# Counting one-hots value by column: a histogram in rounds of four groups

### Which function is being tuned?

```python
edge_index = jnp.stack([src, dst])
h = jnp.maximum(_layernorm(x), 0.0)
x = x + L0(h, edge_index, edge_attr_8)      # 8 heads of 8
h = jnp.maximum(_layernorm(x), 0.0)
x = x + L1(h, edge_index)                   # project to 128, two attention layers of 4 heads, project to 64
return x

# L0: attention over the edges into a node
logits = sum(q[dst] * k[src], -1) * scale + attn_bias
attn = segment_softmax(logits, dst)
out = segment_sum(v[src] * attn, dst) @ Wo + bo

# L1: each of its two layers, rows = src, cols = dst
att = exp(clip(einsum('ehd,ehd->eh', q[rows], k[cols]), -10, 10))
agg = segment_sum(att / (segment_sum(att, rows)[rows] + 1e-8) * v[cols], rows)
embeds = layer_norm(agg + embeds)
```

### What was edited?

The 104 groups are taken in 26 rounds of four. Each one-hot tile is laid out value by column, so that the four columns of a group lie next to each other, and VectorE makes the one-hots of a whole round with one operation for the high digit and one for the low digit. ScalarE makes the low one-hots of the last group in two rounds of three, 17 groups instead of 34. One matmul per group multiplies all four high one-hots (128 stationary columns) with all four low one-hots (512 moving columns); its 128 x 512 sums in PSUM hold the counts of every pair of columns, of which only the pairs of equal columns belong to the histogram. These are taken out once at the end: a product with a 0/1 pattern, a sum over the four columns, and a matmul that adds four partitions each to a row of H. The constants for it are made at the start, by three more iotas on GpSimd and five more operations on VectorE. Three rounds of one-hots are held instead of four groups, in the buffer of the later gathers.

```diff
-AHEAD = 4
+AHEAD = 3
+ROUND = 4
+ROUNDS = NEG // ROUND
...
+        near16 = take(2, P, EG, dt=f16)
...
+        low16 = [take(ROUND, P, EG, dt=f16) for _ in range(AHEAD)]
+        high16 = [take(ROUND, HI, EG, dt=f16) for _ in range(AHEAD)]
+        iota_c = take(P, EG, dt=f16)
...
         def sort_vector(dve):
-            for g in range(NEG):
-                since(dve, s_ohu, g - AHEAD + 1)
-                done = highs(high16[:, g % AHEAD, :, :], g)
-                if g % 3 < 2:
-                    done = lows(low16[:, g % AHEAD, :, :], g)
+            for r in range(ROUNDS):
+                since(dve, s_ohu, r - AHEAD + 1)
+                own = ROUND - (r % 3 > 0)
+                for to, digit, many, width in ((high16, khi, ROUND, HI), (low16, klo, own, P)):
+                    at = slice(r * ROUND * EG, (r * ROUND + many) * EG)
+                    shape = [P, many, width, EG]
+                    done = nc.vector.tensor_tensor(
+                        to[r % AHEAD][:, 0:many, :, :],
+                        digit[:, at].rearrange("p (g c) -> p g c", c=EG).unsqueeze(2).to_broadcast(shape),
+                        iota_c[:, 0:width, :].unsqueeze(1).to_broadcast(shape), ALU.is_equal)
                 done.then_inc(s_oh, 1)
 
-            dve.wait_ge(s_ohu, NEG)
+            dve.wait_ge(s_ohu, ROUNDS)
+            vstep(nc.vector.tensor_tensor(pairs, PAIRS.rearrange("p (e c) -> p e c", c=EG),
+                                          same.unsqueeze(1).to_broadcast([P, P, EG]), ALU.mult))
+            nc.vector.tensor_reduce(paired, pairs, AX.X, ALU.add).then_inc(s_pairs, 1)
+            dve.wait_ge(s_paired, 1)
             vstep(nc.vector.tensor_copy(cnt, H))
...
         def sort_tensor(pe):
-            for g in range(NEG):
-                pe.wait_ge(s_oh, g + 1)
-                k = g // 3
-                if g % 3 == 2:
-                    pe.wait_ge(s_low, k + 1)
-                for j in range(EG):
-                    done = count(high16[:, g % AHEAD, j, :],
-                                 near16[:, k % 2, j, :] if g % 3 == 2 else low16[:, g % AHEAD, j, :])
+            for r in range(ROUNDS):
+                pe.wait_ge(s_oh, r + 1)
+                k = r - r // 3 - 1
+                for g in range(ROUND):
+                    low = low16[r % AHEAD][:, g, :, :]
+                    if r % 3 > 0 and g == ROUND - 1:
+                        pe.wait_ge(s_low, k + 1)
+                        low = near16[:, k % 2, :, :]
+                    done = nc.tensor.matmul(PAIRS, high16[r % AHEAD][:, g, :, :].rearrange("p h c -> p (h c)"),
+                                            low.rearrange("p e c -> p (e c)"), start=r + g == 0,
+                                            stop=r == ROUNDS - 1 and g == ROUND - 1)
                 done.then_inc(s_ohu, 1)
+            pe.wait_ge(s_pairs, 1)
+            pe.wait_ge(s_same, 1)
+            nc.tensor.matmul(H, gather4, paired, start=True, stop=True,
+                             skip_group_check=True).then_inc(s_paired, 1)
...
         def lows_scalar(act):
             act.wait_ge(s_key, 1)
-            for k in range(NEG // 3):
-                since(act, s_ohu, 3 * (k - 1))
+            turns = [r for r in range(ROUNDS) if r % 3 > 0]
+            for k, r in enumerate(turns):
+                if k >= 2:
+                    act.wait_ge(s_ohu, turns[k - 2] + 1)
                 for j in range(EG):
-                    c = (3 * k + 2) * EG + j
-                    done = nc.scalar.activation(near16[:, k % 2, j, :], iota16[:, :], ACT.Abs, scale=-1.0,
+                    c = (r * ROUND + ROUND - 1) * EG + j
+                    done = nc.scalar.activation(near16[:, k % 2, :, j], iota16[:, :], ACT.Abs, scale=-1.0,
                                                 bias=klo_f[:, c:c + 1])
```

More of the change, by code:

```diff
@@ L53 @@
 FIRST = [OWN[C - 1]] + OWN[:C - 1]
-assert (2 + AHEAD) * EG * P // 2 <= (NP - 1) * T
+assert AHEAD * ROUND * EG * (P + HI) // 2 + EG * P // 2 <= SLOTS * TG * 2 * DM and NEG % ROUND == 0
+assert EG & (EG - 1) == 0 and HI * EG == P and EG * P <= 512
 assert NB % CB == 1 and N % P and ENDS[-1] == NEG and NPAD - N < P
@@ L153, in build @@
         diag = take(2 * EG, P, dt=f16)
-        zeros16 = take(P, dt=f16)
         Hs = take(2, P + 3)[0:HI]
@@ L236, in build @@
         kv_near = kv_flat[:, 0:near].rearrange("p (a b c) -> p a b c", a=SLOTS, b=TG)
+        take = taker(kv_flat, 0)
+        low16 = [take(ROUND, P, EG, dt=f16) for _ in range(AHEAD)]
+        high16 = [take(ROUND, HI, EG, dt=f16) for _ in range(AHEAD)]
+        iota_c = take(P, EG, dt=f16)
         take = taker(kv_flat, near)
@@ L245, in build @@
         iota_t = chunks[:, NB * D0:NB * D0 + T]
+        take = taker(chunks, 0)
+        pairs, paired = take(P, EG), take(P)
+        same_i, same = take(EG, dt=i32), take(EG)
+        quarter_i, quarter, gather4 = take(1, dt=i32), take(1), take(HI)
         take = taker(chunks, 0)
@@ L269, in build @@
         s_oh = sem("s_oh")
+        s_same = sem("s_same")
+        s_pairs = sem("s_pairs")
+        s_paired = sem("s_paired")
         s_ohu = sem("s_ohu")
@@ L402, in build @@
         H = banks[0][0:HI, 0:P]
+        PAIRS = banks[1][:, 0:P * EG]
         KEYS = [banks[2 + n][:, 0:2 * P] for n in range(2)]
@@ L559, in sort_tensor @@
         def sort_tensor(pe):
-            nc.tensor.matmul(H, zeros16[:, 0:HI], zeros16, start=True, stop=True, skip_group_check=True)
             def count(high, low):
                 return nc.tensor.matmul(H, high, low, start=False, stop=True, skip_group_check=True)
-            for g in range(NEG):
-                pe.wait_ge(s_oh, g + 1)
-                k = g // 3
-                if g % 3 == 2:
-                    pe.wait_ge(s_low, k + 1)
-                for j in range(EG):
-                    done = count(high16[:, g % AHEAD, j, :],
-                                 near16[:, k % 2, j, :] if g % 3 == 2 else low16[:, g % AHEAD, j, :])
+            for r in range(ROUNDS):
[9 more added lines that the diff above has]
+                                            stop=r == ROUNDS - 1 and g == ROUND - 1)
                 done.then_inc(s_ohu, 1)
+            pe.wait_ge(s_pairs, 1)
+            pe.wait_ge(s_same, 1)
+            nc.tensor.matmul(H, gather4, paired, start=True, stop=True,
+                             skip_group_check=True).then_inc(s_paired, 1)
             pe.wait_ge(s_seed, 1)
@@ L580, in transposes @@
             def transposes(g, b):
-                pe.wait_ge(s_oh, NEG + g + 1)
+                pe.wait_ge(s_oh, ROUNDS + g + 1)
                 for j in range(EG):
@@ L804, in constants_gpsimd @@
             nc.gpsimd.iota(iota16[:, :], [[1, P]], base=0, channel_multiplier=0, **kw)
+            nc.gpsimd.iota(iota_c, [[1, P], [0, EG]], base=0, channel_multiplier=0, **kw)
+            nc.gpsimd.iota(same_i, [[1, EG]], base=P, channel_multiplier=-1)
+            nc.gpsimd.iota(quarter_i, [[1, 1]], base=0, channel_multiplier=1)
             nc.gpsimd.iota(iota_t, [[1, T]], base=0, channel_multiplier=0, **kw).then_inc(s_const, 1)
@@ L813, in constants_vector @@
             nc.vector.memset(ones16[:, :], 1.0)
-            nc.vector.memset(zeros16, 0.0)
             dve.wait_ge(s_const, 1)
@@ L822, in constants_vector @@
             dve.wait_ge(s_mask, 1)
+            vstep(nc.vector.tensor_scalar(same_i, same_i, EG - 1, None, ALU.bitwise_and))
+            nc.vector.tensor_scalar(same, same_i, 0, None, ALU.is_equal)
+            vstep(nc.vector.tensor_scalar(quarter_i, quarter_i, EG.bit_length() - 1, None, ALU.logical_shift_right))
+            vstep(nc.vector.tensor_copy(quarter, quarter_i))
+            nc.vector.tensor_scalar(gather4, iota[:, 0:HI], quarter, None, ALU.is_equal).then_inc(s_same, 1)
         def load_weights(sp):
```

### Where does the old version spend its time?

How to read it: one execution, slowest core, us unless ns; L and a number is a source line. 1 busy time by engine, 2 the same in 40 slices (tenths; PEclk the granted TensorE clock), 3 DMA queues, 4 the chain that set the end, 5 groups by cost and what they waited for, 6 DMA issues and landing times.

```text
span 2726.3 us, 37984 instructions
## 1 busy us (share of the span) xinstructions
PE 1983.6 (73%) x10636; PEld 1635.1 (60%) x10636; DVE 1748.4 (64%) x6142; ACT 1134.3 (42%) x3028; POOL 1729.9 (63%) x1769
## 2 busy tenths in 40 slices
PE   7788888851466667760996787888776877777775
PEld 5555555540343444440874777888774877777775
DVE  9777777781489887658984454454445545445454
ACT  8444444430055556541123444444443444444441
POOL 1477777776777777760001777777772777777772
PEclk9555555565578888775997777666777677777775
DMA  2000000012322223240002444444443444444432
GB/s 87 4 5 5 5 5 5 5 29 71 83 74 79 75 77 82 76 60 0 2 2 82 129 128 132 129 129 130 130 125 79 127 131 125 131 130 126 130 119 33
DMA packets 114113, 209.46 MB, mean 77 GB/s; under 512 B 46138, under 2 KB 57212, under 8 KB 113532
## 3 DMA queue, kind: packets, MB, share of 16 engines
q0 software_dynamic: 69632, 146.42, 19.7%
q1 hardware_dynamic: 44284, 60.61, 7.3%
HBM read 193.30 MB, written 13.60 MB: 76 GB/s over the span
## 4 chain that ended last, share of the span: by engine, by line
POOL 43%; PE 19%; issue 16%; DVE 15%; DMA 3%; ACT 3%; DVEq 0%; SPq 0%; POOLq 0%
POOL arena L1316 17%; POOL kv L922 12%; POOL kv L1316 12%; PE PS L606 5%; PE PS L1183 5%; DVE arena L445 2%; PE PS L583 2%; POOL sorted_d L664 2%; DVE arena L521 2%; DVE arena L515 1%; DMA kv<-kv_d,S 1%; ACT arena L618 1%; PE PS L603 1%; DVE arena L440 1%; PE PS L1419 1%
## 5 line engine op out<-in xcount | busy, mean ns | idle before, releaser
L1316 POOL DMA_INDIRECT arena<-kv_d,S x528 | 512.8, 971 | 160.9 <-issue 159.9
L1316 POOL DMA_INDIRECT kv<-kv_d,S x352 | 343.4, 976 | 331.4 <-DMA kv_d<-arena 224.7
L664 POOL DMA_INDIRECT sorted_d<-S,rows x416 | 415.0, 998 | 198.8 <-issue 170.3
L1419 PE MATMUL PS<-work,R 128*128 128x128 f32 x1760 | 519.7, 392 | 24.3 <-DVE work L1351 23.8
L1410 PE MATMUL PS<-arena,work 128*128 x1760 | 374.7, 379 | 220.8 <-DVE work L1335 208.2
L922 POOL DMA_INDIRECT kv<-kv_d,S x440 | 427.4, 971 | 147.1 <-issue 127.1
L1410 PEld LDWEIGHTS PS<-arena,work 128*128 128x128 f32 x1760 | 324.3, 275 | 232.1 <-issue 231.6
L1419 PEld LDWEIGHTS PS<-work,R 128*128 128x128 f32 x1760 | 373.3, 262 | 39.8 <-issue 39.2
L1421 PEld LDWEIGHTS PS<-wts,R 128*128 128x128 f32 x1760 | 367.1, 258 | 0.0
L760 PE MATMUL PS<-kv,work 128*128 128x440 f16 x832 | 221.5, 424 | 147.6 <-DVE work L738 146.6
L1392 ACT ACTIVATE wts<-red 128x16 f32<-128x16 f32 x220 | 47.5, 216 | 632.8 <-DVE red L1343 632.8
(11 more groups left out here) (266 smaller groups left out, 3160.8 us busy)
## 6 DMA issues: line engine op xcount, KB each, us to landing
work<-segT_d SPq DMA_DIRECT2D x165, 256.0 KB, 3.4
kv<-kv_d,S POOLq DMA_INDIRECT x792, 2.6
arena<-kv_d,S POOLq DMA_INDIRECT x528, 2.8
sorted_d<-S,rows POOLq DMA_INDIRECT x416
kv_d<-arena SPq DMA_DIRECT2D x12, 512.0 KB, 2.9
sorted_d<-S SPq DMA_DIRECT2D x1, 2200.0 KB, 7.7
S<-sorted_d SPq DMA_DIRECT2D x1, 2040.0 KB, 8.9
work<-in_edge_attr_dram SPq DMA_DIRECT2D x1, 1660.0 KB
```

The costliest lines, as they stand in the source:

```text
L664: gp.indirect_dma_start(out=sorted_d, out_offset=bass.IndirectOffsetOnAxis(ap=rows0[0:n, c:c + 1], axis=0), in_=S0[0:n, c, :], in_offset=N ...
L1316: gp.indirect_dma_start(out=ring[s][:, j, :], out_offset=None, in_=kv1_d[l], in_offset=bass.IndirectOffsetOnAxis(ap=S1[:, t, 1:2], axis=0) ...
L1419: nc.tensor.matmul(PS[:, ds(blocks[g % 3][j] * DM, DM)], R[:, s, j, :], vw[:, n % 3, j, :], start=False, stop=True, skip_group_check=True)
```

### How long did it take before?

| | |
|---|---|
| median of three runs | 2729.82 us |
| span of the profiled execution | 2726.3 us |
| TensorE busy | 1983.6 us (73%) |
| VectorE busy | 1748.4 us (64%) |
| ScalarE busy | 1134.3 us (42%) |
| GpSimd busy | 1729.9 us (63%) |
| the counting stage in the chain | 7.34 to 75.22 us |

### Did it help?

Change in run time: -0.98%.

The changed kernel took 2705.39 us, the median of four runs (2699.10 to 2706.81); the kernel before took 2729.92 us in the four beside them. The ratio is 0.9902, with a 95% interval of 0.9889 to 0.9916: 24.5 us faster.

What follows compares the result with a forecast made beforehand. ScalarE and VectorE were taken to bound the counting stage, which the sort awaits. From 7 us, VectorE's 38, some 4 for start and stall and about 2 at the end start the scan near 51 instead of 75: 2705 us, range 2697 to 2719.

Steps and rivals of the forecast that it cites:

- VectorE's price per element: Counting stage, one-hot writes: half the former 1.0 ns an element, making 38 us for VectorE's work instead of 67; chance 0.85.
- The gain passes on: Behind the counting stage: the chain is unchanged, so the scan's earlier start makes the kernel 24 us less.
- The prediction's sum: Counting stage: from 7 us, VectorE's 38 us, some 4 us for start and stall, about 2 us for the end.
- ScalarE's floor: Counting stage: ScalarE's share falls from 34 groups to 17, at 1.92 us each 33 us.
- VectorE's start price: Counting stage: about 0.17 us for each of VectorE's 52 instructions, beside the price of their elements.
- The stall: Counting stage, VectorE against GpSimd's copies: some 4 us with the start; one earlier operation was held 3.01 us.
- worst case: Element price stays 1.0 ns: 67 us, 3 us stall, 2 us end; stage 4 us longer, kernel 2734 us; slower 0.04.
- the 104 merged matmuls: TensorE in the counting stage: 104 matmuls of 512 columns take 30 us at the earlier rate.
- the scan: Scan of the counts, after the counting stage: starts near 51 us instead of 75.

### Why was the prediction right, and where its terms were off?

- **The main cause: VectorE's price per element halved.** The prediction took half the price, 0.5 ns instead of 1.0, as likeliest, because in the new layout all three operands run through adjacent 16-bit values. It was so: 0.50 ns an element in the changed kernel. With the old layout put back, everything else as changed, it was 1.04 ns, the counting stage ended at 75.35 us (before the change 75.22, after it 48.53), and the kernel took 2735.71 us where the kernel before took 2734.36, its median beside this run and the others below that put one part back. The Trainium skill, "VectorE: DVE Perf Modes", section "Mode 2×_1P", states two results a cycle for 16-bit operands with step one, and the trace agrees: 0.50 against 1.04 ns.
- **The gain passes on.** The prediction had all that follows the stage stay as it was. The stage ended 26.7 us earlier, and the scatters of the sort behind it start 26.7 us earlier and end 26.6 us earlier. The kernel's median fell by 24.5 us, to 2705.39 us.
- **The path was not the one predicted.** The prediction's sum ran over VectorE, with ScalarE's groups 5 us below it. In the changed kernel VectorE's one-hots were done at 45.15 us and ScalarE's last group at 46.14: ScalarE ends the stage.
- **ScalarE's floor was mis-sized.** The prediction put its 17 groups at the old 1.92 us each, 33 us. Stored at every fourth place, a group takes 2.10 us, 35.7 us in all, and ScalarE also waited 0.86 us and 1.68 us for TensorE. Both engines bound the stage, and its smaller share was needed: with 25 groups on ScalarE the stage ended at 63.98 us and the kernel took 2721.14 us.
- **VectorE's start price was over-estimated.** From the mean durations the prediction put 0.17 us (its two rows give 0.17 to 0.18) on each of 52 operations and so 38 us on VectorE's work. Means of operations that overlap hold more than they cost: with one operation per group of four columns instead of one per round, 139 more cost 9.4 us, 0.067 us each. At the pace of the 14 rounds before the stall the whole work is 33.9 us.
- **The stall was sized right.** VectorE loses time while GpSimd copies; the prediction allowed some 4 us for this and the start together. The 14 rounds before took 18.29 us for 31,232 elements; at that pace the last 12 (26,624 elements) would have taken 15.6 us, and they took 19.30: 3.7 us more.
- **Its worst case was a little too dark.** For an element price that stays at 1.0 ns the prediction had the stage 4 us longer, with a stall of 3 us in it. With the old layout put back VectorE never paused, GpSimd waited instead, and the stage was 0.1 us longer.
- **TensorE was free only through the merged matmul.** The prediction put the 104 merged matmuls at 30 us, below the two other engines, and so it was: TensorE was busy for 27.25 of the 37.9 us from 7.3 to 45.2 us. What it did not price is the merging. With four matmuls per group on the new layout each took 0.118 us, the stage ended at 59.05 us and the kernel took 2716.85 us: the merged matmul saves 10.5 us that the layout would otherwise take back.
- **In sum** the prediction put the scan, counted from the copy of the counts that opens it, near 51 us, and the copy started at 48.53: VectorE's 4 us too many were partly made up by ScalarE's price and waits. That the kernel's time came within 0.4 us of the 2705 predicted is luck: the stage gained 2.7 us more than the 24 of the prediction, and the medians show 2.2 us less than the stage.

The parts do not add, since the stage ends on its slowest engine: put back alone, the layout costs 26.8 us of the stage, ScalarE's share (25 groups) 15.5, the four matmuls 10.5, the operation per group 5.4.

### What carries over to other kernels?

For 16-bit elementwise work with a repeated operand, lay the data so that no operand is repeated along the innermost axis, even if the adjacent run is only four values long: here that halved the price. Then follow the new layout to every engine that writes or reads it, since the one that was free may end the stage: ScalarE's spread stores cost 9% a group (2.10 against 1.92 us), and TensorE's spread moving reads would have cost 10 us had the matmul not been reshaped to read everything side by side. Where two engines share a stage, rebalance their shares with the new prices, or the faster one only waits: with 25 groups on ScalarE instead of 17 the stage ended 15.5 us later.

### What did the runs show of the hardware that was not expected?

- **A spread moving operand doubles a matmul at full clock.** 128 moving columns at every fourth 16-bit place took 0.117 us, side by side 0.055 us, both at granted clock 1.00; a spread stationary operand cost nothing that could be seen. The spread ones were no slower at a granted clock of 0.50: eleven to a microsecond at either. ScalarE's passes into every fourth place took 0.34 us each in the chain (1.36 / 4), side by side 0.295 (1.18 / 4). The Trainium skill, "SBUF — State Buffer", section "Door 1: The DMA port swizzle", in its note on cachelines, gives eight 16-bit values as the distance that can be strided for free; at a distance of four the measurements differ, and they decide.
- **Who waits, VectorE or GpSimd, went with whether VectorE had paused.** Where VectorE ran two-input operations without a pause for 63.84 us, a GpSimd operation of 1.98 us lasted 45.9 us, from 26.80 us until 1.5 us after VectorE's last one-hots at 71.24 us; where VectorE had paused 0.25 us for a matmul, 0.9 us before GpSimd started, GpSimd went through and VectorE lost 3.7 us. GpSimd's memset at 7.4 us took 3.76 to 3.77 us in all eight kernels, with VectorE as busy. The Trainium skill, "SBUF — State Buffer", section "Who interferes with whom", states that a VectorE instruction with two SBUF inputs contends with a GpSimd instruction that reads SBUF and not with one that only writes it; these rows agree. Why the one or the other waits is not shown by the runs.
- **TensorE's clock fell in the stage.** After 2.68 us of idleness behind VectorE's stall a stretch of 3.4 us shows a granted clock of 0.52, the lower of its two levels (1.2 of 2.4 GHz), and its 512-column matmuls took 0.43 us instead of 0.21. The eight matmuls at the very start took 3.59 us, 0.45 us each, though their stretch shows 1.00; why is not shown.
